# Routing rounds without matrix products, and expert matrices read by TensorE at computed addresses

## The diff under test

w1's row 0 is subtracted by GpSimd during the convolution (its row 0 comes as a broadcast load to all partitions, b1 already stands in row 0 of the input), in a buffer that w2 has left, so the w2 and w1 splits move forward. TensorE takes w1's parts in place at computed addresses, as it did w2's, and the 39 copies of 256 KB go; SyncE reads the row table alone, TensorE one expert a tile, six tiles ahead, instead of all 39 at the start. b2 by the gates is no longer added to the residual before the tiles: it opens the accumulation in the banks into which the sums are turned at the end. Two `kv_product` steps are reordered against `toeplitz`, and GpSimd begins after the first layer norm.

```diff
-            sp.dma_start(w2raw[:], w2_d).then_inc(s_w2raw, 16)
-            sp.wait_ge(s_aex, 8)
-            sp.dma_start(w1raw, w1_d).then_inc(s_w1raw, 16)
+            sp.dma_start(wraw[:], w2_d).then_inc(s_w2raw, 16)
+            sp.wait_ge(s_fw, 2 * CH)
+            sp.wait_ge(s_kv0t, 2 * CH)
+            for i in range(2):
+                if i:
+                    sp.wait_ge(s_w1s, E // 2)
+                sp.dma_start(row0, w1r_d[0:1, i * NTOK:(i + 1) * NTOK].broadcast_to([P, NTOK])).then_inc(s_row, 16)
+                sp.wait_ge(s_row, 32 * i + 16)
+                zeros = pad_d[0:NT, 0:C].rearrange("t c -> () t c")
+                sp.dma_start(row0[0:1, :].rearrange("p (t c) -> p t c", c=C), zeros).then_inc(s_row, 16)
+                sp.wait_ge(s_wl, (i + 1) * E // 2)
+                a = slice(i * E // 2 * F, (i + 1) * E // 2 * F)
+                sp.dma_start(wraw[:, a], w1_d[:, a]).then_inc(s_w1raw[i], 16)
             sp.wait_ge(s_tz, 12)
-            sp.dma_start(b1raw, b1_d).then_inc(s_b1raw, 16)
-            sp.dma_start(frow, frow_d).then_inc(s_b1raw, 16)
...
             for u in range(U):
-                sp.dma_start(xs[u], rows_d[bass.ds(held[u][1], P), :]).then_inc(s_xl[u], 16)
-            for u in range(XB, U):
-                sp.dma_start(w1t[u], w1p[:, bass.ds(held[u][0] * (2 * F), 2 * F)]).then_inc(s_w1t[u], 16)
+                sp.dma_start(xs[u], rows_d[bass.ds(held[u], P), :]).then_inc(s_xl[u], 16)
...
+            def w1_less_row(k):
+                pool.wait_ge(s_row, 32 * (2 * k // E + 1))
+                pool.wait_ge(s_w1raw[2 * k // E], 16)
+                a = slice(k * F, (k + 1) * F)
+                nc.gpsimd.tensor_tensor(wraw[:, a], wraw[:, a], row0[:, k % 4 * F:(k % 4 + 1) * F], ALU.subtract).then_inc(s_w1s, 1)
+            pool.wait_ge(s_xn[0], 2)
             toeplitz(0, 0, GG // 4)
...
             toeplitz(4)
+            for k in range(E // 2):
+                w1_less_row(k)
             toeplitz(5)
+            for k in range(E // 2, E):
+                w1_less_row(k)
...
             toeplitz(2)
             toeplitz(3)
-            kv_product(0)
+            kv_product(0, (0, 1))
             toeplitz(4)
+            kv_product(0, (2, 3))
             toeplitz(5)
             kv1(0)
...
             kv1(1)
+            toeplitz(10)
             kv_product(1)
-            toeplitz(10)
             toeplitz(11)
...
                 if c + 2 < CH:
                     project(c + 2)
-                if c:
-                    w1_less_row(2 * c - 2)
-                    w1_less_row(2 * c - 1)
-            w1_less_row(E - 2)
-            w1_less_row(E - 1)
...
-                if c:
-                    b2_by_gates(c - 1)
-            b2_by_gates(CH - 1)
...
-            for c in range(CH):
-                dve.wait_ge(s_bx, c + 1)
-                a = slice(c * CN, (c + 1) * CN)
-                v.tensor_tensor(x2[:, a], ps[2 + c % 2], x2[:, a], ALU.add).then_inc(s_xb, 1)
...
-            def up(t, u, loads, first=False):
+            def up(t, u, first=False):
                 b, bx = u % 2, u % XB
                 pe.wait_ge(s_fxl, t + 1)
-                pe.wait_ge(s_w1t[u], 16 * loads)
...
-                    hi, lo = (w1t[u][:, at + f * P:at + (f + 1) * P] for at in (0, F))
+                    hi, lo = (w1p[:, bass.ds(held[t] * (2 * F) + at + f * P, P)] for at in (0, F))
                     ins = parts(ps[2 + b][:, f * P:(f + 1) * P], [(hi, xsh[bx]), (hi, xsl[bx]), (lo, xsh[bx])])
...
             def step(t, u, k, at):
                 if exists(at, 4):
                     x_transpose(t + 4, (u + 4) % U, k + (u + 4) // U + 1)
+                if exists(at, AHEAD):
+                    load_experts(t + AHEAD)
...
+            for c in range(PC):
+                mm_(ps[c][:, 0:PN], b2s[0:E, :], gt[:, c * PN:(c + 1) * PN], start=True, stop=False)
             for c in range(PC):
                 pe.wait_ge(s_ysum[c % 2], c // 2 + 1)
                 for i in range(PN // P):
                     a = c * PN + i * P
-                    ins = nc.tensor.transpose(ps[c][:, i * P:(i + 1) * P], yb[0][:, a:a + P], ident)
+                    ins = mm_(ps[c][:, i * P:(i + 1) * P], yb[0][:, a:a + P], ident, start=False, stop=i == PN // P - 1)
```

More of the change, by code:

```diff
@@ L60 @@
 XB = 3
-LOADED = 8
+AHEAD = 6
 S = 32.0
 UN = 1.0 / (S * S)
-_W = [("ident", P), ("lessrow", P), ("ones", P), ("hm", P), ("hm8", HEADS),
+_W = [("ident", P), ("ones", P), ("hm", P), ("hm8", HEADS),
       ("iota", E), ("ebase", E + 1), ("jt", TAB), ("ids", 2 * NT)]
@@ L83, in constants @@
     put("ident", np.eye(P))
-    put("lessrow", S * np.eye(P) * (p[:, None] > 0) - S * (p[:, None] == 0) * (p[None, :] > 0))
     put("ones", 1.0)
@@ L99, in half_constants @@
     return np.concatenate([p[:, None] < p[None, :], np.ones((P, P), bool)], 1).astype(np.float16)
[L102 to L106, removed]
 def padding():
@@ L113, in padding, with build @@
     return a
-def build(nc, cst_d, half_d, frow_d, pad_d, x_tok, x_ch, wq_d, band_d, pw_d, wproj_d, bn_d, wg_d, w1_d, b1_d, w2_d, b2_d, out_d):
+def build(nc, cst_d, half_d, pad_d, x_tok, x_ch, wq_d, band_d, pw_d, wproj_d, bn_d, wg_d, w1_d, w1r_d, w2_d, b2_d, out_d):
     rows_d = nc.dram_tensor("expert_rows", [DUMMY + SPARE * P, ROW], F32, kind="Internal").ap()
@@ L159, in build @@
         w2v = w2p[:].rearrange("p (k s h) -> p k s h", s=2, h=C)
-        w2raw = sb("w2raw", E * F)
+        wraw = sb("wraw", E * F)
         b2s = sb("b2s", C)
@@ L171, in build @@
         ar_kv.again()
-        w1raw = ar_kv(E * F)
+        gt = ar_kv(NTOK)[0:E]
         rt = sb("rt", 512 + K * NT * E)
@@ L184, in build @@
         ar_ln.again()
-        w1t = [ar_ln(2 * F, F16) for _ in range(U)]
         xsh, xsl = [ar_ln(P, F16) for _ in range(XB)], [ar_ln(P, F16) for _ in range(XB)]
@@ L189, in build @@
         qf = [ar_qf(NTOK) for _ in range(2)]
+        row0 = qf[1]
         ar_qf.again()
@@ L208, in build @@
         otc = [ar_x(CN) for _ in range(2)]
-        b1raw, b1hi, b1lo = (ar_x(F, dt)[0:E] for dt in (F32, F16, F16))
-        frow = ar_x(E * P, F16)[0:E]
         BW = GG * KS * WW
         bandf = [sb(f"bandf{i}", BW) for i in range(2)]
-        gt = bandf[0][0:E, 0:2 * CN]
         aex = [sb("aex0", B * NW)[:], bandf[1][:, 0:B * NW]]
@@ L264, in build @@
         s_band = [sem(f"band_loaded{i}") for i in range(2)]
-        s_w1raw, s_w2raw, s_b1raw, s_b1p = sem("w1_loaded"), sem("w2_loaded"), sem("b1_loaded"), sem("b1_parts")
+        s_w1raw, s_w2raw = [sem(f"w1_loaded{i}") for i in range(2)], sem("w2_loaded")
+        s_row, s_w1s = sem("row0_spread"), sem("w1_less_row0")
         s_fill = sem("rows_filled")
-        s_wproj, s_w1x, s_wh, s_wl = sem("wproj_loaded"), sem("w1_less_first_row"), sem("w_hi"), sem("w_lo")
-        s_b2s, s_gm, s_gt, s_gc, s_bx, s_xb = (sem(n) for n in ("b2_scaled", "gates_by_expert", "gates_transposed", "gates_copied", "b2_by_gates", "x2_with_b2"))
+        s_wproj, s_wh, s_wl = sem("wproj_loaded"), sem("w_hi"), sem("w_lo")
+        s_b2s, s_gm, s_gt, s_gc = (sem(n) for n in ("b2_scaled", "gates_by_expert", "gates_transposed", "gates_copied"))
         s_pads = sem("pads_zero")
@@ L287, in build @@
         s_xl = [sem(f"tile_loaded{u}") for u in range(U)]
-        s_w1t = [sem(f"tile_weights_loaded{u}") for u in range(U)]
         s_fT, s_fxh, s_fxl, s_L1, s_ge1, s_fhh, s_fhl, s_L2, s_y, s_meta = (sem("ffn_" + n) for n in (
@@ L369, in load_tables @@
             def load_tables(t):
[L371 to L374, removed]
+                held[:] = nc.values_load_multi_w_load_instructions(
+                    rtab[0:1, t:t + U], engines=[mybir.EngineType.SP], min_val=0, max_val=DUMMY + (SPARE - 1) * P,
+                    skip_runtime_bounds_check_because="the table holds rows of tiles only")[1]
             load_tables(0)
-            sp.wait_ge(s_wl, 2 * E)
-            sp.wait_ge(s_q1, CH)
-            for u in range(XB):
-                sp.dma_start(w1t[u], w1p[:, bass.ds(held[u][0] * (2 * F), 2 * F)]).then_inc(s_w1t[u], 16)
             sp.wait_ge(s_fill, 16 * (E + 1))
@@ L400, in _ @@
                     load_tables(t)
-                load(t, t % U)
+                u = t % U
+                sp.wait_ge(s_fT, t - U + 1)
+                sp.wait_ge(s_meta, t - U + 1)
+                sp.dma_start(xs[u], rows_d[bass.ds(held[u], P), :]).then_inc(s_xl[u], 16)
             load_results(sp, 0)
@@ L525, in w2_hi @@
                     act.wait_ge(s_w2raw, 16)
-                copy(w2v[:, k * FB:(k + 1) * FB, 0], w2raw[:, k * F:(k + 1) * F].rearrange("p (k h) -> p k h", h=C), S).then_inc(s_wh, 1)
+                copy(w2v[:, k * FB:(k + 1) * FB, 0], wraw[:, k * F:(k + 1) * F].rearrange("p (k h) -> p k h", h=C), S).then_inc(s_wh, 1)
             def w1_hi(k):
-                act.wait_ge(s_w1x, k + 1)
-                copy(w1v[:, k, 0], ps[k % 2]).then_inc(s_wh, 1)
+                act.wait_ge(s_w1s, k + 1)
```

(68 more changed lines are left out.)

## The computation

```python
x = x + _L0_conv_ref(_ln_c(x), ...)       # 8 x 128 x 16 x 16: qkv, 5x5 depthwise, linear attention, projection
t = _to_tokens(x)                          # 2048 tokens of 128 channels
t = t + _L0_ffn_ref(_ln_t(t), ...)

def _L0_ffn_ref(x, W_g, w1, b1, w2, b2):   # 8 experts, 2 for each token, 128 -> 512 -> 128
    logits = jnp.einsum('bsh,he->bse', x, W_g)
    probs = jax.nn.softmax(logits, axis=-1)
    top_w, top_idx = jax.lax.top_k(probs, K)
    h = jnp.einsum('bsh,ehf->bsef', x, w1) + b1
    h = jax.nn.gelu(h, approximate=False)
    expert_out = jnp.einsum('bsef,efh->bseh', h, w2) + b2
    sel = jnp.take_along_axis(expert_out, top_idx[..., None], axis=2)
    return jnp.einsum('bskh,bsk->bsh', sel, top_w)
```

## Where the time went without the edit

| what | value |
|---|---|
| time, median of 3 runs | 292.88 us (290.36 to 293.7) |
| profiled execution | 290.42 us, span 288.6 us |
| PE / DVE / POOL / ACT busy | 77% / 65% / 48% / 38% |
| mean granted TensorE clock | 0.835 of full |
| 120 to 150 us (routing) | PE busy 20.25 us, clock 0.87, POOL 15.68 us |
| 150 to 181 us (routing) | PE busy 20.86 us, clock 0.50, POOL 15.39 us |
| 181 to 198 us | PE busy 11.54 us, clock 0.50, DMA share 0.47 |
| 214 to 234 us (tiles) | PE busy 17.47 us, clock 1.00, DMA share 0.71, 229 GB/s |
| 253 to 271 us (tiles) | PE busy 15.64 us, clock 1.00, DMA share 0.40 |
| chain that ended last | PE 55%, DVE 14%, SyncE's queue 9%, DMA 7% |
| last scatter to the end | 270.6 to 288.6 us |

### Profiler output for the unedited kernel

The page is one execution under the profiler, slowest core; times in us unless marked ns, Lnnn a source line. Parts: engine busy times, 40 slices in busy tenths (PEclk is TensorE's granted clock), DMA queues, the critical chain, the costliest instruction groups (busy, mean ns, idle before and its releaser), DMA issues.

```text
span 288.6 us, 5833 instructions
## 1 busy us (share of the span) xinstructions
PE 220.9 (77%) x1877; PEld 174.1 (60%) x1877; DVE 187.1 (65%) x541; ACT 109.0 (38%) x242; POOL 138.8 (48%) x173
## 2 busy tenths in 40 slices
PE   0659999699999895974927497965999689699242
PEld 0335979699999895852504021324999688699220
DVE  3999999793376877698072548122897677677132
ACT  2454080003200224277253461203776567567100
POOL 2499400854976000017755536010488776677531
PEclk9959999989999997898685555555899999999855
DMA  6800350300000080001110101371666667662193
GB/s 191 319 0 1 129 254 8 140 0 3 0 3 0 3 291 14 2 0 55 47 48 28 46 18 57 89 244 35 201 215 219 212 206 247 202 227 94 45 320 112
DMA packets 21692, 31.23 MB, mean 108 GB/s; under 512 B 3336, under 2 KB 13968, under 8 KB 21264
## 3 DMA queue, kind: packets, MB, share of 16 engines
q1 hardware_dynamic: 17136, 24.08, 24.9%
q0 software_dynamic: 2272, 4.69, 4.9%
q10 hardware_dynamic: 2256, 2.10, 2.2%
HBM read 14.90 MB, written 6.73 MB: 75 GB/s over the span
## 4 chain that ended last, share of the span: by engine, by line
PE 55%; DVE 14%; SPq 9%; DMA 7%; issue 7%; ACT 3%; POOL 1%; ACTq 1%; POOLq 0%
PE ps L1062 19%; PE ps L1015 6%; PE ps L1205 5%; SPq L396 4%; PE ps L1032 4%; SPq L371 3%; PE ps L1215 3%; PE ps L1089 2%; SPq L394 2%; PE ps L1207 2%; DMA ar_qf<-rank_rows 2%; DMA ar_t<-expert_rows 2%; PE ps L1295 2%; PE ps L1115 2%; DMA ar_ln<-in_x_tok 1%
## 5 line engine op out<-in xcount | busy, mean ns | idle before, releaser
L329 POOL TENSOR_TENSOR ar_t<-bandf,pwt 128x640 f32<-128x640 f32 (+1 forms) x48 | 50.5, 1091 | 37.9 <-PE ps L1062 29.0
L439 POOL DMA_INDIRECT expert_rows<-ar_t,rt x32 | 31.1, 971 | 57.6 <-ACT ar_t L584 49.1
L1062 PEld LDWEIGHTS ps<-ar_x,ar_t 128*128 128x128 f32 x480 | 55.1, 193 | 1.2 <-issue 1.2
L1062 PE MATMUL ps<-ar_x,ar_t 128*128 128x128 f32 (+2 forms) x480 | 55.7, 276 | 0.0
L452 POOL DMA_INDIRECT rank_rows<-ar_t x39 | 38.5, 987 | 27.2 <-ACT ar_t L477 17.2
L1015 PE MATMUL ps<-ar_ln 128*128 128x128 f16 x468 | 34.4, 226 | 0.3 <-DVE ar_ln L968 0.3
L1015 PEld LDWEIGHTS ps<-ar_ln 128*128 128x128 f16 x468 | 31.1, 102 | 1.1 <-DVE ar_ln L968 0.7
L477 ACT ACTIVATE ar_kv<-ps 128x512 f32<-128x512 f32 x16 | 8.7, 597 | 54.7 <-PE ps L1077 45.7
L976 DVE SCALAR_TENSOR_TENSOR ar_t<-ar_t 128x512 f16<-128x512 f32 x39 | 27.0, 693 | 1.3
L477 ACT ACTIVATE ar_t<-ps 128x512 f32<-128x512 f32 x39 | 23.3, 597 | 9.9 <-PE ps L1015 9.5
L1295 PE MATMUL ps<-w2p,ar_t 128*128 x312 | 26.1, 221 | 0.0
(11 more groups left out here) (143 smaller groups left out, 374.2 us busy)
## 6 DMA issues: line engine op xcount, KB each, us to landing
ar_ln<-w1p SPq DMA_DIRECT2D x39, 256.0 KB
ar_t<-expert_rows SPq DMA_DIRECT2D x39, 65.0 KB
w2raw<-in_w SPq DMA_DIRECT2D x1, 2048.0 KB, 8.4
ar_kv<-in_w SPq DMA_DIRECT2D x1, 2048.0 KB, 8.1
bandf<-in_band SPq DMA_DIRECT2D x3, 640.0 KB, 7.3
ar_ln<-in_x_tok SPq DMA_DIRECT2D x4, 256.0 KB, 4.2
ar_u<-in_x_ch ACTq DMA_DIRECT2D x1, 1024.0 KB, 4.9
ar_qf<-rank_rows SPq DMA_DIRECT2D x4, 256.0 KB, 4.9
```

Source lines behind the costliest of these rows:

```text
L329: ins = engine.tensor_tensor(out[:, o, g0:g1], band, w.unsqueeze(2).unsqueeze(3).broadcast_to(shape), ALU.mult)
L439: pool.indirect_dma_start(rows_d, bass.IndirectOffsetOnAxis(ap=posu[:, r * NT + t:r * NT + t + 1], axis=0), rr[r][:, t, :], None).then_inc ...
L1062: ins = mm_(out[:, :, y0:y1], th[h % 2][:, at:at + P], xpv[ty][:, :, g, y0 + dy:y1 + dy], start=dy == 2, stop=dy == 1)
```

## A guess before measuring

After the convolution, routing rounds, the first tile's wait and 39 expert tiles were taken to run in series. Savings of 10 + 12.5 + 5 + 6 = 33.5 us off 292.9 gave about 259 us, 8 times in 10 between 249 and 271.

## Measured

Change in run time: +2.8%.

The changed kernel takes 297.4 us (median of 4 runs, 296.05 to 299.23) against 291.62 us before (median of 4, 288.5 to 293.7); the ratio is 1.028, with a 95% interval of 1.0155 to 1.0404. The ratio compares fast runs alone, of the kernel before 288.5 and 290.36 us, since its two others were over 1.5% above the fastest; the medians given here differ by 2.0%. Every run of the changed kernel is slower than every run of the kernel before, so the loss is clear; whether it is above 2% is not settled. The profiled execution took 296.05 us, with a span of 294.2 us; that of before had 288.6 us.

The account below looks back on a forecast made before the run.

Parts of the forecast that it names:

- Tiles: 1.55 us each, a gain of 6 us: 39 expert tiles: 1.46 us unhindered on PE, GpSimd right behind at about 1.42, so 1.55 expected; saves 6 us.
- the strongest way to end slower: Expert tiles: one expert read and 12 more computed addresses stall TensorE's sequencer, 2.8 us a tile, ending near 308; called unlikely.
- Routing freed of the products, 10 us: Routing rounds: without the subtraction products GpSimd's 32 scatters become the limit, about 40.5 us instead of 50.9; saves 10 us.
- Last scatter to first tile, 12.5 us: Wait before the first tile: without the matrices' copies ahead, scatter landing plus row load takes about 5.5 us; start 12.5 nearer.
- Convolution, 5 us: Convolution: new order fills PE's 4.4 us around the masks, b1's row wait goes, VectorE loses about 2; net 5 us.
- The b2 products at the end hidden behind the loads of the results: After the tiles: b2 products, up to 8 us at half clock, fit into the 11 us before the first sum.
- The three terms ahead of the tiles: Forecast savings before the expert tiles: routing 10 us, last scatter to first tile 12.5, convolution 5.

## Review

### Why the prediction was wrong

The forecast was 259 us (249 to 271), faster with a chance of 0.96; measured were 297.4 us, slower by 2.8% (interval 1.6 to 4.0).

The main cause: TensorE's instruction stream, the list that its sequencer works off in order, became the limit of the 39 expert tiles (each 12 products "up" with w1, 12 "down" with w2 and a transposition). Taking w1 in place doubled the newly computed addresses from 8 to 16 a tile and added the read of one table value, and a tile went from 1.46 us unhindered to 2.72. With w1 at constant addresses, and nothing else altered, the kernel took 266.87 us in place of 296.05 and a tile 1.87 us; with the table reads ahead of the tiles as well, 258.93 us and 1.46 us. By these runs one computed address costs 0.106 us (2.72 - 1.87 = 0.85, by 8), and one table read 0.40 us (2.72 against 2.32 us a tile in a run that read the experts of the first 20 tiles ahead). Then the 24 products and one transposition of a tile, with their waits, take 2.32 - 16 x 0.106 = 0.62 us of the stream. By this estimate the kernel before stood at 0.62 + 8 x 0.106 = 1.47 us of instruction stream against 1.46 us of products: it had no room for a ninth address. Its trace bears the estimate out. In five unhindered tiles from 206 us on, the last of down's 8 address instructions started 0.45, 0.40, 0.41, 0.36 and 0.34 us before its product: the lead of the stream was already shrinking.

Step by step:

- **Tiles: 1.55 us each, a gain of 6 us. This step failed, by 39 us:** the tiles took 106.05 us where they had taken 72.65. It rested on the remark that down's computed addresses run without a gap, so more of them would be free. It also counted 12 of them in down and 12 new ones in up; the stream holds 8 and 8. Down's computed addresses ran without a gap only behind the 12 products of up, whose addresses were constants. The stream ran ahead while those were worked off: in the five tiles named above each address instruction started 0.34 to 0.94 us before its product. In the changed kernel it is 0.09 us, and never above 0.15, from the second tile to the last. The kernel before shows the price itself, in the timeline of PE at its last tiles, where no up stands ahead of down any more (L1295 is down's first 8 products, each with a newly computed address):

```profile
265.83 0.61 PE L1295 MATMUL ps<-w2p,ar_t 128*128 x8
266.28 0.39 PE L1299 MATMUL ps<-w2p,ar_t 128*128 x4
266.51 1.07 PE L1295 MATMUL ps<-w2p,ar_t 128*128 x8
267.41 0.39 PE L1299 MATMUL ps<-w2p,ar_t 128*128 x4
267.63 1.11 PE L1295 MATMUL ps<-w2p,ar_t 128*128 x8
```

  The same 8 products take 0.61 us behind an up and 1.07 or 1.11 behind another down, at the same full clock; L1299, which uses addresses already computed, stays at 0.39. In the changed kernel every down from the second on looks like the second kind:

```profile
212.26 1.15 PE L996 MATMUL ps<-ar_ln,w1p 128*128 128x128 f16 x12 [0.17 <-issue]
213.41 1.07 PE L1246 MATMUL ps<-w2p,ar_t 128*128 x8
214.32 0.38 PE L1250 MATMUL ps<-w2p,ar_t 128*128 x4
214.54 0.28 PE L1216 MATMUL ps<-cst,ar_t 128*128 128x128 f32 x1
214.99 0.23 PE L996 MATMUL ps<-ar_ln,w1p 128*128 128x128 f16 x1 [0.16 <-issue]
```

  The prediction had named a stalled sequencer as the strongest way to end slower, with 2.8 us a tile, and set it aside. The Trainium skill, Perfetto Trace Analysis, "Sequencer Loop", tells the two kinds apart: an engine's instruction is pushed into a queue, a control instruction is executed by the sequencer itself. By that an address costs the array nothing as long as the queue holds work, which this trace bears out with 0.61 against 1.07 us.
- **That the weights are read out of the large tensor** is not what costs: at constant addresses in that same tensor a tile took 1.46 us. Nor is it the operand: with w2's addresses constant and w1's computed the kernel took 266.64 us and a tile 1.87 us, as in the opposite case. With only w1's low parts at constant addresses, 12 computed ones a tile, it took 278.15 us and a tile 2.24 us: the cost comes address by address.
- **Routing freed of the products, 10 us: right.** GpSimd's 32 scatters now follow each other without a wait, most of them every 1.26 or 1.27 us, and the stretch from the first to the end of the last fell from 50.9 to 40.6 us.
- **Last scatter to first tile, 12.5 us: right in kind, 14.9 measured.** Of the 18.3 us from the end of the last scatter to the first transposition 3.4 are left: the rest of the scatter's landing (2.26 us from its start), the issue of a load of rows and the load.
- **Convolution, 5 us: the term was mis-sized, 2.4 measured** (first scatter at 126.4 in place of 128.75). The wait at the masks did go, but TensorE had stood idle there for 1.06 + 1.33 = 2.4 us, not for the 4.4 that the forecast counted. The wait for b1's rows (3.3 us idle before) was replaced by one of 4.5 us, for ScalarE, at 106.5 to 111 us. And the split of w2 on VectorE moved to where GpSimd builds a matrix. In the changed kernel (shortest, median, longest in ns):

```profile
L729 DVE SCALAR_TENSOR_TENSOR w2p<-wraw,w2p x8: 680/1755/1756, 63.8 to 74.5; 128x512 f16<-128x512 f32 x8
```

  Before, the same instruction took 684 ns in the median (94.1 to 106.8 us, GpSimd idle). From 64 to 75 us GpSimd is busy 10.19 of 11 us. Five of the eight took 1.755 us, each of them beside an instruction of GpSimd that took 1.71 to 1.72 us in place of 1.28; the one that began after GpSimd's last took 0.680. The chain that set the end holds 9.9 us of the eight. That the two engines disturb each other is read from this overlap; no run took it apart, and how much of the missing 2.6 us it is stays open.
- **The b2 products at the end hidden behind the loads of the results: right.** Last scatter to end took 18.0 us before and 17.8 after.

The three terms ahead of the tiles missed by +0.3, +2.4 and -2.6 us and came out in sum by chance: the first transposition was forecast for 170.4 us and stood at 170.35.

With the tile stage alone put back as it was (w1 copied into buffers, both tables read by SyncE, TensorE's table reads ahead of the tiles), the kernel took 267.48 us, a ratio of 0.922 (0.9146 to 0.9296) to the kernel before. The routing part of the forecast was sound; the loss lies in the tile stage, and there in the new computed addresses and the reads: with up's addresses constant and the reads ahead, the new stage ran in 1.46 us a tile.

### What to carry to other kernels

Count what TensorE's instruction stream has to do for a tile, not its products alone: every newly computed address stood as an instruction of its own here, cost 0.106 us, and was free only as long as queued products covered it; 24 products of 128 columns at full clock and a transposition covered eight, three products for each. A transfer that only turns a computed address into a constant one can be worth its bytes: one of SyncE's addresses replaced eight of TensorE's, and with the old tile stage the kernel took 267.48 us in place of 297.4. To learn whether an instruction is free in a trace, look for the place where the cover is missing (the last tiles, a stage's start), not at the steady state where it is hidden.

### What the runs showed of the hardware

- One computed address costs TensorE's stream the same for the stationary and the moving operand: 1.87 us a tile in both cases. With 8, 12 and 16 addresses and one read the tile takes 1.87, 2.24 and 2.72 us.
- Reading one value of a table in SBUF by TensorE costs 0.40 us of its stream (2.32 against 2.72 us a tile in one and the same run, with 16 computed addresses; 1.46 against 1.87 in two runs with 8); the kernel before read 39 of them within 4.65 us, in groups of 8, 0.12 each.
- The Trainium skill, TensorE: Matmul & The Clock Gate, "Wait — 56ns, not 53.3ns?", gives 55 to 56 ns from one product of 128 columns to the next at 2.4 GHz. The 12 products of up took 0.66 us between up's start and down's at constant addresses (190.12 to 190.78), 55 ns each, which agrees; with computed addresses up's 12 took 1.15 us, 96 ns each.
- A VectorE instruction of 128x512 elements (float32 and float16 in, float16 out, all in SBUF) took 1.755 us in place of 0.684, five times of eight, while GpSimd was building its matrix, and GpSimd's instruction 1.72 in place of 1.28. The same pair of times stands at the split of w1, of the same shape: three took 1.61 to 1.76 us beside GpSimd's subtraction, the fourth, begun after it, 0.677.
